# Shifted value tile made by ScalarE instead of two transfers; gate columns interleaved for one transpose and one narrow eviction

### What does this kernel compute?

```python
x = x + 0.5 * ffn(layernorm(x))     # x: 16 batches x 512 tokens x 256, f32
x = x + attn(layernorm(x))          # 16 heads of 16, window of 64 keys, softmax
x = x + 0.5 * ffn(layernorm(x))
# ffn(X):
shared  = silu(X @ sW1 + sb1) @ sW2 + sb2               # hidden width 128
act     = sqrt(softplus(X @ routing_W.T + expert_bias)) # 8 experts
combine = top-2 of act as an (n, 8) matrix of gates, 0 elsewhere
y_e     = silu(X @ rW1[e] + rb1[e]) @ rW2[e] + rb2[e]
return shared + sum_e combine[:, e] * y_e
```

### What was edited?

- Step VS moves from SyncE to ScalarE (behind the eviction ph0 in its lists): two ScalarE copies of 64 partitions x 768 elements fill the parts of `vb` that hold values; zeros are set once at the start.
- `cfs` shrinks from 4x128 to 32x4 columns (column 4c+t is gate column c of token tile t), so one 128x128 transpose turns all of it. `cr` evicts 32x128, `ct` 128x128.
- The gate spread selects the rows of a token tile and needs four matmuls of 128 columns in place of one of 512. The second-bias product keeps four matmuls, now with one stationary tile and a bias tile for each token tile; those bias tiles take more small loads and DVE operations at the start.
- aR gets a wait on the residual of the pass before, which comes from an earlier instruction of the same engine.

```diff
-    CR = P
+    CR = 32
-        b2s = sb("b2s", [P, D], F32R)
+        b2s = sb("b2s", [P, NT, D], F32R)
-        cfs = sb("cfs", [P, NT, CR])
-        cft = sb("cft", [P, L], F32R)
+        cfs_ = sb("cfs", [P, CR, NT])
+        cfs = cfs_.rearrange("p c t -> p t c")
+        cft = sb("cft", [P, P], F32R)
...
# ScalarE's list (the same in HEAD and TAIL); VS leaves SyncE's
-cth1-6 ex1-5 vh1-5 ex2-5 ph0-5 ex3-5 ph1-5 pt1-4 ...
+cth1-6 ex1-5 vh1-5 ex2-5 ph0-5 VS-5 ex3-5 ph1-5 pt1-4 ...
...
-                    for r in (32, 40, 48):
-                        sp.dma_start(b2f[r:r + E, :], rb2).then_inc(w_b2, 16)
-                    for r in (56, 57):
-                        sp.dma_start(b2f[r:r + 1, :], sb2.rearrange("(a d) -> a d", a=1)).then_inc(w_b2, 16)
+                    for k in range(3):
+                        for t in range(NT):
+                            sp.dma_start(b2f[E * NT * k + t:E * NT * (k + 1):NT, :], rb2).then_inc(w_b2, 16)
+                    sp.dma_start(b2f[3 * E * NT:(3 * E + 2) * NT, :],
+                                 sb2.rearrange("(a d) -> a d", a=1).partition_broadcast(2 * NT)).then_inc(w_b2, 16)
...
-                elif s == "VS":          # SyncE
-                    sp.wait_ge(a_vl, 2 * b + 2)
-                    wait(sp, a_pv, NJ * b - 1)
-                    sp.dma_start(vb[0:64, ...], va[64:128, :, 0:NBLK - 1, :]).then_inc(a_vs, 16)
-                    sp.dma_start(vb[64:128, ...], va[0:64, :, 1:NBLK, :]).then_inc(a_vs, 16)
+                elif s == "VS":          # ScalarE
+                    act.wait_ge(a_vl, 2 * b + 2)
+                    wait(act, a_pv, NJ * b - 1)
+                    nc.scalar.activation(both(vb_, 0)[0:64], both(va_, 0)[64:P], ACT.Copy).then_inc(a_vs, 1)
+                    nc.scalar.activation(both(vb_, 0)[64:P], both(va_, 1)[0:64], ACT.Copy).then_inc(a_vs, 1)
...
-                    nc.scalar.activation(cfrow, bank(s[0] + "C", b)[0:E, :], ACT.Copy).then_inc(f_cr, 1)
+                    nc.scalar.activation(cfrow, bank(s[0] + "C", b)[0:E * NT, 0:P], ACT.Copy).then_inc(f_cr, 1)
...
-                    nc.scalar.activation(cft[:], bank(s[0] + "C", b), ACT.Copy).then_inc(f_cth, 1)
+                    nc.scalar.activation(cft[:], bank(s[0] + "C", b)[:, 0:P], ACT.Copy).then_inc(f_cth, 1)
...
-                    for t in range(NT):
-                        mm = nc.tensor.transpose(tile[:, t * P:(t + 1) * P], cfs[:, t, :], ident[:])
-                    mm.then_inc(f_ct, 1)
+                    nc.tensor.transpose(tile[:, 0:P], cfs_[:, :, :].rearrange("p c t -> p (c t)"), ident[:]).then_inc(f_ct, 1)
...
-                    nc.tensor.matmul(spread_to(m), sel[:, m:m + 1].to_broadcast([P, P]), cft[:], start=True, stop=True) \
-                        .then_inc(f_gpe, 1)
+                    for t in range(NT):
+                        mm = nc.tensor.matmul(spread_to(m)[:, t * P:(t + 1) * P], sel[:, t, m:m + 1].to_broadcast([P, P]), cft[:],
+                                              start=True, stop=True)
+                    mm.then_inc(f_gpe, 1)
...
-                            mm = nc.tensor.matmul(yb[:, t, :], cft[:, t * P:(t + 1) * P], b2s[:],
+                            mm = nc.tensor.matmul(yb[:, t, :], cft[:], b2s[:, t, :],
```

More of the change, by code:

```diff
@@ L28 @@
     "ACT": """
-cth1-6 ex1-5 vh1-5 ex2-5 ph0-5 ex3-5 ph1-5 pt1-4 ex4-5 pt2-4 pgh1-4 pt3-4 pt4-4 pgh2-4 qN2-6 ph2-5 pt5-4
+cth1-6 ex1-5 vh1-5 ex2-5 ph0-5 VS-5 ex3-5 ph1-5 pt1-4 ex4-5 pt2-4 pgh1-4 pt3-4 pt4-4 pgh2-4 qN2-6 ph2-5 pt5-4
 pgh3-4 ex5-5 pgh4-4 ph3-5 qxh0-6 ex6-5 pt6-4 qxh1-6 pgh5-4 ph4-5 pgh6-4 ex7-5 ph5-5 qen-6 pt7-4 pt8-4 ex8-5
@@ L49 @@
     "SP": """
-qsp4-7 qsp5-7 qsp6-7 qsp7-7 QW0-5 ST00-5 ST01-5 pG1-4 OUT-7 QW1-5 psp0-4 psp1-4 psp2-4 psp3-4 VS-5 ST10-5
+qsp4-7 qsp5-7 qsp6-7 qsp7-7 QW0-5 ST00-5 ST01-5 pG1-4 OUT-7 QW1-5 psp0-4 psp1-4 psp2-4 psp3-4 ST10-5
 psp4-4 psp5-4 psp6-4 psp7-4 ST11-5 qG1-6 qsp0-6 qsp1-6 qsp2-6 qsp3-6 LX-2
@@ L74 @@
 qh00=0 pcr=1 pct=1 qh01=0 vh0=0 pN2=2 vh1=0 pt1=1 pt2=1 pt3=1 pgh1=1 pt4=1 pgh2=1 qh10=0 pgh3=1 pgh4=1
-qh11=0 pt5=1 pgh5=1 ex0=0 pt6=1 ex1=0 pt7=1 pgh6=1 ex2=0 pt8=1 ph0=0 ex3=0 pxh0=2 ph1=0 pgh7=1 pxh1=2 ex4=0
+qh11=0 pt5=1 pgh5=1 ex0=0 pt6=1 ex1=0 pt7=1 pgh6=1 ex2=0 pt8=1 ph0=0 VS=0 ex3=0 pxh0=2 ph1=0 pgh7=1 pxh1=2 ex4=0
 ph2=0 ex5=0 pgh8=1 ph3=0 ex6=0 ph4=0 pen=2 ex7=0 pt0=2 ph5=0 ex8=0 pgh0=2 ph6=0 ex9=0 ph7=0 aN2=1 ex10=0
@@ L78 @@
 ex14=0 ph12=0 pt2=2 qh10=1 ex15=0 qh11=1 ph13=0 pgh2=2 vh0=1 ph14=0 pt3=2 pt4=2 ph15=0 pgh3=2 pgh4=2 cth1=0
-ex0=1 vh1=1 ex1=1 pt5=2 ex2=1 ph0=1 pt6=2 pgh5=2 ph1=1 qN2=0 pgh6=2 ex3=1 pt7=2 pt8=2 qxh0=0 ex4=1 ph2=1
+ex0=1 vh1=1 ex1=1 pt5=2 ex2=1 ph0=1 pt6=2 pgh5=2 ph1=1 qN2=0 pgh6=2 VS=1 ex3=1 pt7=2 pt8=2 qxh0=0 ex4=1 ph2=1
 qxh1=0 pgh7=2 ex5=1 ph3=1 pgh8=2 ex6=1 ph4=1 qen=0 ex7=1 qt0=0 ph5=1 ex8=1 ph6=1 ph7=1 qcr=0 qct=0 cth0=1
@@ L108 @@
     "SP": """
-LX=0 LW1s=0 LW1r=0 LW2s=0 LW2r=0 LX=1 LWb2=0 LWvo=0 LWqk=0 LX=2 pG1=1 psp0=1 psp1=1 psp2=1 psp3=1 QW0=0 VS=0
+LX=0 LW1s=0 LW1r=0 LW2s=0 LW2r=0 LX=1 LWb2=0 LWvo=0 LWqk=0 LX=2 pG1=1 psp0=1 psp1=1 psp2=1 psp3=1 QW0=0
 psp4=1 psp5=1 ST00=0 ST01=0 psp6=1 psp7=1 QW1=0 ST10=0 ST11=0 LX=3 pG1=2 psp0=2 psp1=2 psp2=2 QW0=1 psp3=2
-psp4=2 ST00=1 ST01=1 psp5=2 QW1=1 psp6=2 psp7=2 VS=1 ST10=1 ST11=1 LX=4 qG1=0 qsp0=0 qsp1=0 qsp2=0 qsp3=0
+psp4=2 ST00=1 ST01=1 psp5=2 QW1=1 psp6=2 psp7=2 ST10=1 ST11=1 LX=4 qG1=0 qsp0=0 qsp1=0 qsp2=0 qsp3=0
 """,
@@ L148 @@
     "ACT": """
-cth1=10 ex1=11 vh1=11 ex2=11 ph0=11 ex3=11 pt1=12 ph1=11 ex4=11 pt2=12 pgh1=12 pt3=12 pt4=12 pgh2=12 qN2=10
+cth1=10 ex1=11 vh1=11 ex2=11 ph0=11 VS=11 ex3=11 pt1=12 ph1=11 ex4=11 pt2=12 pgh1=12 pt3=12 pt4=12 pgh2=12 qN2=10
 ph2=11 pt5=12 pgh3=12 ex5=11 pgh4=12 ph3=11 qxh0=10 ex6=11 pt6=12 qxh1=10 pgh5=12 ph4=11 pgh6=12 ex7=11
@@ L161 @@
 qgh7=11 vh0=13 ph14=12 qgh8=11 qh10=13 pgh0=14 qh11=13 ph15=12 ex0=13 cth1=12 ex1=13 pcr=14 vh1=13 pct=14
-ex2=13 ph0=13 ex3=13 pt1=14 ph1=13 ex4=13 pt2=14 pgh1=14 pt3=14 pt4=14 pgh2=14 pgh3=14 ph2=13 qN2=12 pt5=14
+ex2=13 ph0=13 VS=13 ex3=13 pt1=14 ph1=13 ex4=13 pt2=14 pgh1=14 pt3=14 pt4=14 pgh2=14 pgh3=14 ph2=13 qN2=12 pt5=14
 ex5=13 pt6=14 pgh4=14 qxh0=12 ph3=13 pgh5=14 qxh1=12 ex6=13 ph4=13 ex7=13 pgh6=14 qen=12 pt7=14 ph5=13
@@ L167 @@
 qt7=12 qgh5=12 ph13=13 qt8=12 qgh6=12 ph14=13 pt0=15 qgh7=12 vh0=14 qgh8=12 qh10=14 pgh0=15 qh11=14 ph15=13
-ex0=14 cth1=13 ex1=14 vh1=14 pcr=15 pct=15 ph0=14 ex2=14 ph1=14 ex3=14 pt1=15 pt2=15 ph2=14 ex4=14 ph3=14
+ex0=14 cth1=13 ex1=14 vh1=14 pcr=15 pct=15 ph0=14 ex2=14 ph1=14 VS=14 ex3=14 pt1=15 pt2=15 ph2=14 ex4=14 ph3=14
 pgh1=15 pt3=15 ex5=14 pt4=15 pgh2=15 qN2=13 pt5=15 pgh3=15 ex6=14 ph4=14 pt6=15 qxh0=13 pgh4=15 ex7=14
@@ L234 @@
     "SP": """
-qsp4=9 qsp5=9 qsp6=9 qsp7=9 QW0=11 ST00=11 ST01=11 QW1=11 pG1=12 OUT=9 psp0=12 psp1=12 psp2=12 VS=11 psp3=12
+qsp4=9 qsp5=9 qsp6=9 qsp7=9 QW0=11 ST00=11 ST01=11 QW1=11 pG1=12 OUT=9 psp0=12 psp1=12 psp2=12 psp3=12
 ST10=11 psp4=12 psp5=12 psp6=12 psp7=12 ST11=11 qG1=10 qsp0=10 qsp1=10 LX=14 qsp2=10 qsp3=10 qsp4=10 qsp5=10
-qsp6=10 qsp7=10 QW0=12 ST00=12 ST01=12 QW1=12 OUT=10 pG1=13 VS=12 psp0=13 psp1=13 psp2=13 psp3=13 ST10=12
+qsp6=10 qsp7=10 QW0=12 ST00=12 ST01=12 QW1=12 OUT=10 pG1=13 psp0=13 psp1=13 psp2=13 psp3=13 ST10=12
 psp4=13 psp5=13 psp6=13 psp7=13 ST11=12 qG1=11 qsp0=11 qsp1=11 qsp2=11 LX=15 qsp3=11 qsp4=11 qsp5=11 qsp6=11
-qsp7=11 QW0=13 ST00=13 ST01=13 QW1=13 OUT=11 pG1=14 VS=13 psp0=14 psp1=14 psp2=14 psp3=14 ST10=13 psp4=14
+qsp7=11 QW0=13 ST00=13 ST01=13 QW1=13 OUT=11 pG1=14 psp0=14 psp1=14 psp2=14 psp3=14 ST10=13 psp4=14
 psp5=14 psp6=14 psp7=14 ST11=13 qG1=12 qsp0=12 qsp1=12 qsp2=12 qsp3=12 qsp4=12 qsp5=12 qsp6=12 qsp7=12
-QW0=14 ST00=14 ST01=14 OUT=12 QW1=14 pG1=15 VS=14 psp0=15 psp1=15 psp2=15 psp3=15 ST10=14 psp4=15 psp5=15
+QW0=14 ST00=14 ST01=14 OUT=12 QW1=14 pG1=15 psp0=15 psp1=15 psp2=15 psp3=15 ST10=14 psp4=15 psp5=15
 psp6=15 ST11=14 psp7=15 qG1=13 qsp0=13 qsp1=13 qsp2=13 qsp3=13 qsp4=13 qsp5=13 qsp6=13 qsp7=13 QW0=15
-ST00=15 ST01=15 QW1=15 OUT=13 VS=15 ST10=15 ST11=15 qG1=14 qsp0=14 qsp1=14 qsp2=14 qsp3=14 qsp4=14 qsp5=14
+ST00=15 ST01=15 QW1=15 OUT=13 ST10=15 ST11=15 qG1=14 qsp0=14 qsp1=14 qsp2=14 qsp3=14 qsp4=14 qsp5=14
 qsp6=14 qsp7=14 OUT=14 OUT=15
@@ L314, in macaron_block @@
         phalf = sb("phalf", [P, NT, 2])
-        rowlo = sb("rowlo", [P, 2])
+        rowlo, rowpick = sb("rowlo", [P, 4]), sb("rowpick", [P, NT])
         xres = sb("xres", [P, NXI + NX1 + 1, NT, D])
@@ L329, in macaron_block @@
         eq = xn_flat[:, NT * E * E:2 * NT * E * E].rearrange("p (t e j) -> p t e j", t=NT, e=E)
-        cfrow = xn_flat[0:E, 2 * NT * E * E:]
+        cfrow = xn_flat[0:E * NT, 2 * NT * E * E:2 * NT * E * E + P]
         rank, top, cf2 = (sb(n, [P, NT, E]) for n in ("rank", "top", "cf2"))
         en, zw, lp, sq = (sb(n, [P, NT, 2]) for n in ("en", "zw", "lp", "sq"))
-        cfs = sb("cfs", [P, NT, CR])
-        cft = sb("cft", [P, L], F32R)
+        cfs_ = sb("cfs", [P, CR, NT])
+        cfs = cfs_.rearrange("p c t -> p t c")
+        cft = sb("cft", [P, P], F32R)
```

(65 more changed lines are left out.)

12 lines of the change are left out of this document (3 added, 9 removed).

### Where does the old version spend its time?

How to read it: one execution, slowest core, us unless ns; L and a number is a source line. 1 busy time by engine, 2 the same in 40 slices (tenths; PEclk the granted TensorE clock), 3 DMA queues, 4 the chain that set the end, 5 groups by cost and what they waited for, 6 DMA issues and landing times.

```text
span 1534.7 us, 41465 instructions
## 1 busy us (share of the span) xinstructions
PE 1500.8 (98%) x13997; PEld 1355.1 (88%) x13997; DVE 1159.2 (76%) x4773; ACT 1132.0 (74%) x3416; POOL 802.3 (52%) x794
## 2 busy tenths in 40 slices
PE   8999999999999999999999999999999999999898
PEld 7988889888988989899898988989998888988788
DVE  6757877868788786877868788786877778786665
ACT  5468787778777887777778777777877778677764
POOL 4444555546455564645546465554655556454443
PEclk9999999999999999999999999999999999999999
DMA  4175537264363735537273453726436362444410
GB/s 120 32 190 148 151 112 192 84 180 132 98 173 106 193 98 149 144 105 185 92 182 117 131 133 122 188 84 180 130 98 174 109 187 82 141 120 129 128 57 28
DMA packets 264408, 199.66 MB, mean 130 GB/s; under 512 B 150875, under 2 KB 220934, under 8 KB 264198
## 3 DMA queue, kind: packets, MB, share of 16 engines
q1 hardware_dynamic: 263988, 196.94, 45.7%
q0 software_dynamic: 32, 0.07, 0.0%
q10 hardware_dynamic: 178, 0.02, 0.0%
HBM read 141.86 MB, written 42.43 MB: 120 GB/s over the span
## 4 chain that ended last, share of the span: by engine, by line
PE 62%; DVE 14%; SPq 6%; issue 6%; DMA 4%; ACT 4%; POOL 4%; DVEq 0%; POOLq 0%; ACTq 0%
PE gb L1083 8%; PE gb L1085 8%; PE gb L1084 8%; PE yb L1083 6%; PE yb L1085 6%; PE yb L1084 6%; PE ptb L1161 5%; PE sb_ L1152 4%; SPq L594 3%; PE cxb L1180 3%; DMA gate<-gates_pair 2%; POOL gl L687 2%; DVE pr L949 2%; SPq L589 2%; PE gb L1202 2%
## 5 line engine op out<-in xcount | busy, mean ns | idle before, releaser
L687 POOL TENSOR_TENSOR gl<-ag,gh 128x512 fp32r<-128x512 f32 x288 | 387.4, 1350 | 309.8 <-ACT gh L790 305.9
L743 ACT ACTIVATE pr<-pr,mx 128x128 f32<-128x128 f32 x1024 | 397.2, 392 | 37.9 <-DVE mx L949 34.3
L670 POOL TENSOR_TENSOR pr<-pr,rinv 128x512 f32<-128x512 f32 x256 | 277.9, 1092 | 230.5 <-DVE rinv L957 229.1
L1083 PE MATMUL yb<-w2h,gh 128*128 128x256 f32 x1152 | 334.1, 290 | 3.3 <-POOL gl L687 2.8
L1084 PE MATMUL yb<-w2h,gl 128*128 128x256 f32 x1152 | 321.5, 279 | 0.0
L1085 PE MATMUL yb<-w2l,gh 128*128 128x256 f32 x1152 | 321.5, 279 | 0.0
L949 DVE CUSTOM_DVE_ANT_0 pr<-sb_,mask 128x128 f32<-128x128 f32 x1024 | 236.1, 286 | 71.8 <-PE ptb L1161 47.4
L805 ACT ACTIVATE tt<-gb,b1half 128x512 f32<-128x512 f32 x288 | 195.8, 681 | 117.3 <-PE gb L1085 101.2
L1083 PE MATMUL gb<-xh,w1h 128*128 128x512 f32 x576 | 241.4, 419 | 2.7 <-DVE ag L1021 2.5
L790 ACT ACTIVATE gh<-ag 128x512 fp32r<-128x512 f32 x288 | 178.8, 627 | 85.4 <-DVE ag L1027 51.7
L1021 DVE SCALAR_TENSOR_TENSOR ag<-gb,b,gate 128x512 f32<-128x512 f32 x256 | 188.7, 745 | 66.7 <-ACT tt L805 34.5
(11 more groups left out here) (159 smaller groups left out, 2800.3 us busy)
## 6 DMA issues: line engine op xcount, KB each, us to landing
gate<-gates_pair SPq DMA_DIRECT2D x240, 256.0 KB, 3.9
ks<-qk_dram SPq DMA_DIRECT2D x256, 128.0 KB, 2.9
qs<-qk_dram SPq DMA_DIRECT2D x512, 64.0 KB, 2.5
qk_dram<-qkh SPq DMA_DIRECT2D x64, 256.0 KB, 2.5
qk_dram<-qkl SPq DMA_DIRECT2D x64, 256.0 KB, 3.2
vb<-va SPq DMA_DIRECT2D x32, 384.0 KB, 7.5
xres<-L_attn_x_dram SPq DMA_DIRECT2D x16, 512.0 KB, 4.8
out_dram<-axn SPq DMA_DIRECT2D x15, 512.0 KB, 3.2
```

Of the source, the lines that this page charges most:

```text
L670: nc.gpsimd.tensor_tensor(pr[:, k], pr[:, k], rinv[:, k, :].unsqueeze(2).to_broadcast([P, NP, P]), ALU.mult).then_inc(a_pn, 1)
L687: nc.gpsimd.tensor_tensor(gl[:, k, :], ag[:, k, :], gh[:, k, :].bitcast(F32), ALU.subtract).then_inc(f_gl, 1)
L743: nc.scalar.activation(pr[:, k, r, :], pr[:, k, r, :], ACT.Exp, bias=mx[:, k, r:r + 1], scale=-1.0, accum_out=rsum[:, k, r:r + 1]).then_in ...
L1083: nc.tensor.matmul(dst, ah, bh, start=start, stop=False, **kw)
```

### How fast was the old version?

| | us |
|---|---|
| median of 3 runs (1535.06 to 1535.86) | 1535.08 |
| span of the profiled execution | 1534.7 |
| PE busy | 1500.8 (98%) |
| DVE busy | 1159.2 (76%) |
| ACT busy | 1132.0 (74%) |
| POOL busy | 802.3 (52%) |

### What did the forecast say?

The prediction took TensorE to bound the steady part. From 1535.1 us it took 7.5 for transposes and added 3 for ScalarE copies and 1 for spreads and start: about 1531.5, predicted as 1531 us, range 1523 to 1540.

### Faster or slower?

The kernel now needs 1.3% more time.

| | us |
|---|---|
| after, median of four runs (undisturbed: 1551.66, 1554.33, 1558.16) | 1556.24 |
| before, median of four runs (undisturbed: 1535.06, 1535.08, 1535.86) | 1535.47 |
| ratio after / before, 95% interval | 1.0129 (1.0108 to 1.0150) |
| span of the profiled execution | 1549.9 |
| PE busy | 1507.1 (97%) |

The account below looks back on a forecast made before the run.

Parts of the forecast that it names:

- The bound: Steady part: TensorE bounds the kernel, busy 98% of the span and carrying 62% of the chain of waits; VectorE carries 14%.
- Transposes: 10.5 us saved, of which 7 to 8 would be gained: Gate transposes on TensorE: three of four go, 0.33 us a pass, 10.5 us over 32 passes, 7 to 8 gained.
- the longer spreads counted at 1: First and last pass: sixteen gate spreads 0.2 us longer each, plus longer bias preparation, cost up to 3 us, 1 counted.
- ScalarE: most of 1.5 us a batch absorbed, 0.2 us charged: Behind the eviction at 700.33: two new copies, 0.75 us each, mostly absorbed by later ScalarE idle time; 3 us charged in all.
- The strongest way to the other side: ScalarE's 1.5 us reaches TensorE whole through banks in 16 batches: 24 us, about 1548 us; slower by over 0.2%: chance 0.23.
- Transfers that go away end no wait: SyncE's removed transfers, 1.3 us per batch, end no wait that the prediction sees.

### Why was the prediction wrong?

The main cause, stated outright: the change moves other tiles in SBUF, and TensorE's matmuls on them get slower; of the 20 us (1.29%) that the change costs, about 11 go with this, and about 8 come from the two ScalarE copies. The gate part (one transpose, narrow evictions), which should have paid for everything, gains nothing. With 32 unused bytes, which put the operand tiles of both feed-forward layers back on good places, the changed kernel stood 0.58% above before, not 1.29%; with the transfers put back as well, 0.08% (interval -0.06 to 0.23%). The sizes are rough (by the intervals 7 to 15 us for the places, 4 to 11 for the copies), and the split holds for this order: with the tiles left on the bad places, putting the transfers back gained nothing that can be told from noise (1.19% against 1.29%).

1. **The bound.** The prediction had TensorE as the bound. Right, and it cuts both ways: 5184 matmuls of the two feed-forward layers that became 1 to 3 ns longer, 11.3 us in busy time, reach the kernel's time. The comparison with and without the 32 bytes gives 11 us. In a stretch of some 860 us in which both ran at a granted clock of 1.00, these matmuls were 6.5 us shorter with the 32 bytes and the stretch 4.4 us, so perhaps two thirds get through.

2. **Addresses (left out).** The prediction's sum had only instructions that the diff names. It had no term for the sizes of `b2s`, `rowpick`, `cfs`, `cft`, `sel`, `va` and `vb`, which push the later tiles by 3104 bytes at first and by 224 to 480 farther on. The operand of the first layer (`xh`) went from a start at remainder 0 by 128 bytes to 32, that of the second (`gh`) from 64 to 32. An unused 32-byte tile in the kernel before costs 0.61% by itself, one of 64 bytes 0.64%. The second is for the most part slower second-layer matmuls; of the first, slower first-layer matmuls are a part, and longer waits behind VectorE (19.5 us for gate broadcasts in place of 12.0) are another whose cause is open. This is the largest missed step: a term put at nothing that measured about 11 us. The Trainium skill, SBUF — State Buffer, section Operand start alignment, states that a float32 operand may start at any multiple of 4 bytes, and says that this is about legality and not speed; the operand tiles here all start on multiples of 32 bytes, within that rule, and the measured times are what told these places apart.

3. **Transposes: 10.5 us saved, of which 7 to 8 would be gained; the longer spreads counted at 1.** The size on the engine was right: 0.11 us in place of 0.44. Half of it is lost at once. In a "q" pass the matmuls close up and the 0.33 us stays. In a "p" pass the transposes end the routing chain, and the next TensorE instruction waits for VectorE's mask step anyway. TensorE's timeline before:

```profile
733.65 0.60 PE L1210 MATMUL gb<-ident,cfs 128*128 128x128 f32 x4
734.98 0.67 PE L1152 MATMUL sb_<-ks,qs 128*128 128x128 f32 x4 [0.73 <-DVE mx L949]
```

and after:

```profile
745.08 0.27 PE L1216 MATMUL gb<-ident,cfs 128*128 128x128 f32 x1
746.40 0.66 PE L1159 MATMUL sb_<-ks,qs 128*128 128x128 f32 x4 [1.06 <-DVE mx L957]
```

The transposes start 1.33 us before the scores in one and 1.32 in the other; the 0.33 us has become idle time (0.73 to 1.06). That leaves some 5 us of 16 "q" passes. The kernel with the gate part alone (the changed kernel with the two transfers put back and the 32 unused bytes) shows even those gone: 1536.1 against 1535.7 us. Its profiled execution took 1537.4 us against 1534.7. Where both ran at a granted clock of 1.00 (307 to 1165 us in the kernel before, some 19 of the 32 passes), it gained 0.5 us. At the two ends the spread, which now takes four matmuls of 128 columns in place of one of 512, cost more than was counted: over the first pass's spreads (29.8 to 36.6 us in the kernel before) it fell back by 2.0 us and over the last's (1505 to 1518 us) by 1.4, 3.4 us in place of 1; the other kernels with the gate part show the same 2.0 and 1.4 to 1.5, and those without it at most 0.1. The clock also differs, both ways: the kernel with the gate part alone spent a short time at the lower of TensorE's two levels (1.2 in place of 2.4 GHz) in 100 to 130 us (granted clock 0.94 over the stretch) and in 245 to 265 us (0.91), and the kernel before in 1220 to 1230 us (0.83), where in each case the other had 1.00. How much of the "q" passes' 5 us goes to the later gate broadcasts was not isolated.

4. **ScalarE: most of 1.5 us a batch absorbed, 0.2 us charged.** The copies took 0.84 us each, where 0.75 had been estimated, and put the ScalarE work that follows them back by 1.6 to 1.7 us. The failed term is the 0.2 us: alone in the kernel before they cost 8.8 us, 0.55 a batch; taken out of the changed kernel with its tiles in place, 7.7 us. The prediction saw ScalarE idle for 1.15 and 1.50 us a little later and counted that as slack. But VectorE's first-layer step waits for the first late tanh. That step in VectorE's timeline of the kernel before:

```profile
704.39 0.75 DVE L1021 SCALAR_TENSOR_TENSOR ag<-gb,b,gate 128x512 f32<-128x512 f32 x1 [0.37 <-DMA gate<-gates_pair]
```

and of the kernel before with the copies alone:

```profile
715.06 0.75 DVE L1022 SCALAR_TENSOR_TENSOR ag<-gb,b,gate 128x512 f32<-128x512 f32 x1 [0.88 <-ACT tt L800]
```

The second kernel's VectorE is 9.64 us behind at the mask steps just before (712.64 against 703.00), 10.67 us at this step, and 10.71 us at the mask steps of the next scores (724.88 against 714.17): what follows in VectorE's fixed order, statistics, mask steps and the inputs of the second layer, is late with it. TensorE's timeline of the kernel before, some 15 us behind the place of the copies, with no idle time:

```profile
715.67 0.56 PE L1152 MATMUL sb_<-ks,qs 128*128 128x128 f32 x4
...
716.89 0.38 PE L1083 MATMUL yb<-w2h,gh 128*128 128x256 f32 x1
```

and of the kernel before with the copies alone:

```profile
725.87 0.66 PE L1153 MATMUL sb_<-ks,qs 128*128 128x128 f32 x4 [0.16 <-DVE mx L950]
...
727.61 0.39 PE L1084 MATMUL yb<-w2h,gh 128*128 128x256 f32 x1 [0.19 <-POOL gl L682]
```

Just before the copies take effect the second kernel's TensorE stood 9.64 us behind the first's. It is 9.83 behind at the next first-layer matmul, where the prediction had looked, 10.20 at these scores (725.87 less 715.67), and 10.72 at this second-layer matmul: 1.08 us lost in this batch, 0.19 of it where it had been looked for. Between the copies of ten batches that ran at full clock (343 to 1169 us) the loss was 0.20 to 1.20 us a batch, 0.78 in the mean, so this batch is one of the dear ones. Only the ends of matmuls are modelled, so the idle times in brackets show less than the starts do.

The strongest way to the other side that the prediction named, the copies reaching TensorE, did come, at a third of its price (8 us, not 24) and for the most part not through the banks. The same VectorE step also needs a gate broadcast, which without the copies often ends its wait: 12.0 us of such waits in the kernel before, 18.3 with the gate part alone, 6.0 in the changed kernel. The later tanh may cover part of what a transfer would have cost.

5. **Transfers that go away end no wait.** This stays open. In the kernels with the ScalarE copies VectorE waited 3.0 to 6.0 us for gate broadcasts, in those with the two transfers 12.0 to 24.6 us; either the transfers delay the broadcasts, or the later tanh hides them, and no run tells which. And the costs do not add. With the tiles in the bad place, the changed kernel was no slower with the copies (1.0129) than with the transfers (1.0119), where the good place shows 0.5%. Bad place and transfers together cost more than each alone: the same 32 bytes are worth 1.1% with the transfers (1.0119 against 1.0008) and 0.7% with the copies. The waits for gate broadcasts, 24.6 against 18.3 us with the transfers, may carry a part of the difference between the two; the rest of these 6 us is open.

### What carries over to other kernels?

When a change alters the size of any on-chip tile, list the start addresses of the matmul operands before and after, and compare the mean duration of matmuls that the change does not touch; if they differ, pad until they are back before judging the change. To place new work on a partly idle engine, look for the first later result that the bound engine waits for, not for the idle time behind it. And read for each saved piece of the bound engine whether a wait follows it directly: what stands before such a wait is worth nothing.

### What did the runs show of the hardware?

The duration of f32r matmuls with 128x128 stationary tiles depended on the start address of their tiles, by 1 to 2%. Second layer (256 columns, `gh`/`gl` stationary): the third matmul of a product started 117.0 to 117.6 ns behind the second with `gh` at remainder 64 or 96 by 128 bytes (six kernels), 118.7 to 119.4 at 0 or 32 (four). First layer (512 columns, `xh`/`xl` moving): 229.1 to 229.7 ns or, in two kernels, 230.1 and 230.3 with `xh` at 0 or 64; 232.4 to 233.0 at 32. The remainder by 128 is not the whole rule: with `gh` at 139808 and at 139936 bytes, both remainder 32, the gap from the third matmul of a product to the next first was 120.3 and 117.8 ns, against 117.3 with `gh` at 139840. Remainder 96 was not seen for `xh`, and the weight tiles never moved, so whether it is the tile's own place or its place relative to the other operand is open. The 128x128 transposes of the probabilities, whose tiles moved too, stayed at 115.3 to 116.2 ns.
